# First batch's output projection in the first loop; shared expert in units of 128 features and 512 tokens, with the router's chain set between them

## The edit

The output projection, residual and statistics of the first batch are placed at fixed steps of the first loop's fifth to seventh group, with PSUM banks of the ring. The shared expert's weights, tokens and hidden rows are each split into a high part (type fp32r) and a low part (the rest, fp32r too), and each product becomes three (high by high, high by low, low by high). It is worked in 8 units of 128 features by 512 tokens, whose up product leaves the features on the partitions, so that the hidden rows need no transposes. GpSimd splits the weights in the loop, ScalarE and VectorE split tokens and hidden rows. The router's product, ranks, slots and gated rows are set between units; the gated rows are made by ScalarE, tile by tile, and no longer by one VectorE instruction. The warming matmuls ahead of the router are gone. The stacked queries and keys are laid out by batch, so that the first batch's room is free for the split weights halfway through the loop. In the diff, c is the batch and f the block of features of a unit.

```diff
+        with ExitStack() as only_b:
+            made = sets(only_b, [
+                ("SX_high1", 0, [KD, S]), ("SX_low1", 1024, [KD, S]), ("SH_high", 27648, [2, S]), ("SH_low", 28672, [2, S]),
+                ("WS_high", 29696, [W0_SLOT]), ("WS_low", 29696 + W0_SLOT, [W0_SLOT]),
+                ("SX_high0", 35840, [KD, S]), ("SX_low0", 36864, [KD, S])])
+        SX_HL = [[made[f"SX_{n}{c}"] for n in HL] for c in range(B)]
+        SH_HL, WS_HL = ([made[f"{v}_{n}"] for n in HL] for v in ("SH", "WS"))
...
+        WITHIN = {(4, 1): ("turned", 0), (4, 3): ("turned", 1), (5, 1): ("projected", 0), (5, 3): ("projected", 1)}
+        STATS_AT = (6, 1)
...
+            if (G, j) in WITHIN:
+                RING.append(WITHIN[G, j])
...
             pool.wait_ge(sem("b_routing"), SLOTS)
-            pool.wait_ge(sem("b_top_gate"), GATED)
             for t in range(TT):
+                if t % QT == 0:
+                    pool.wait_ge(sem("b_top_gate"), GATE + t + QT)
...
-            pe_transpose_tokens(pe, X, "x_ready", lambda t: t + 1, batches=(0,))
-            keep_warm(4, 14)
-            pe_transpose_tokens(pe, X, "x_ready", lambda t: t + 1, batches=(1,))
-            keep_warm(4, 4)
...
+            def route():
+
+                pe.wait_ge(sem("route_in"), 32)
+                pe.wait_ge(sem("xT_ready"), 3)
+                for t in range(TT):
+                    for k in range(KD):
+                        ins = nc.tensor.matmul(PS[:, 6, t * E0:(t + 1) * E0], XT[:, k, t * P:(t + 1) * P], rw0[:, k, :],
+                                               start=k == 0, stop=k == KD - 1)
+                ins.then_inc(sem("b_routing"), 1)
+
+            def shared_up(n):
+
+                c, f, p = n // 4, n % 4, n % 2
+                if f == 0:
+                    pe.wait_ge(sem("sx_low"), c + 1)
+                if n == 0:
+                    pe.wait_ge(sem("ws_low"), 2)
+                for g in range(2):
+                    wait(pe, sem("b_silu" if g == 0 else "b_h"), n - 1)
+                    for at, (w, x) in enumerate(PRODUCTS):
+                        for k in range(KD):
+                            col = (k * 2 + g) * F0 + f * P
+                            ins = nc.tensor.matmul(PS[:, 2 * g + p, :], WS_HL[w][:, col:col + P], SX_HL[c][x][:, k, :],
+                                                   start=at == 0 and k == 0, stop=at == 2 and k == KD - 1)
+                    ins.then_inc(sem("b_gate" if g == 0 else "b_up"), 1)
+
+            def shared_down(n):
+
+                c, f, p = n // 4, n % 4, n % 2
+                pe.wait_ge(sem("b_ht"), n + 1)
+                if f == 0:
+                    wait(pe, sem("b_y"), QT * c)
+                for i in range(QT):
+                    for at, (h, w) in enumerate(PRODUCTS):
+                        col = KD * 2 * F0 + f * D
+                        ins = nc.tensor.matmul(PS[:, 4 + i // 2, i % 2 * D:(i % 2 + 1) * D],
+                                               SH_HL[h][:, p, i * P:(i + 1) * P], WS_HL[w][:, col:col + D],
+                                               start=f == 0 and i % 2 == 0 and at == 0, stop=f == 3 and at == 2,
+                                               skip_group_check=True)
+                ins.then_inc(sem("b_down"), 1)
...
+            shared_up(0)
+            shared_up(1)
+            pe_transpose_tokens(pe, X, "x_ready", lambda t: t + 1, batches=(1,), bank=4)
+            route()
+            shared_down(0)
+            for n in range(2, TT):
+                shared_up(n)
+                if n == 2:
...
-            pe.wait_ge(sem("w_shared0"), 32)
-            stream(pe, step)
+                shared_down(n - 1)
+            turn_x(TT, 0, TT // 2)
+            shared_down(TT - 1)
+            stream(pe, step, start=TT)
...
+            def copy_xT(nth, c, bank):
+
+                act.wait_ge(sem("tokens_turned"), nth)
+                nc.scalar.activation(XT[:, :, c * S:(c + 1) * S], PS[:, bank:bank + 2, :], ACT.Copy)\
+                    .then_inc(sem("xT_ready"), 1)
...
+            def x_high(c):
+
+                act.wait_ge(sem("xT_ready"), c + 2)
+                if c == 1:
+                    act.wait_ge(sem("ws_low"), 2)
+                nc.scalar.activation(SX_HL[c][0][:, :, :], XT[:, :, c * S:(c + 1) * S], ACT.Copy).then_inc(sem("sx_high"), 1)
...
+            def silu(n):
+
+                act.wait_ge(sem("b_gate"), n + 1)
+                wait(act, sem("b_h"), n - 1)
+                nc.scalar.activation(SG[:, n % 2, :], PS[:, n % 2, :], ACT.Silu).then_inc(sem("b_silu"), 1)
+
+            def h_high(n):
+
+                act.wait_ge(sem("b_h"), n + 1)
+                wait(act, sem("b_down"), n - 1)
+                nc.scalar.activation(SH_HL[0][:, n % 2, :], HB[:, n % 2, :], ACT.Copy).then_inc(sem("b_hturned"), 1)
+
+            def gate_rows(c):
+
+                act.wait_ge(sem("b_top_gate"), GATE)
+                for t in range(QT * c, QT * (c + 1)):
+                    nc.scalar.activation(XS0[:, t, :], X[:, t, :], ACT.Copy, scale=gate[:, t:t + 1])\
+                        .then_inc(sem("b_top_gate"), 1)
+
+            act.wait_ge(sem("eps_set"), 2)
+            load_table(ACT.Sqrt)
+            root(0)
+            copy_xT(1, 1, 2)
+            copy_xT(2, 0, 0)
+            x_high(0)
+            root(1)
+            silu(0)
+            silu(1)
+            h_high(0)
+            copy_xT(3, 1, 6)
+            h_high(1)
+            x_high(1)
+            silu(2)
+            h_high(2)
             act.wait_ge(sem("b_routing"), TOP1)
             nc.scalar.activation(en[:, :], mx[:, :, 0], ACT.Exp, scale=-1.0).then_inc(sem("b_top_gate"), 1)
+            for n in range(3, TT):
+                silu(n)
+                h_high(n)
+                if n - 3 < B:
+                    gate_rows(n - 3)
...
+            def x_low(c):
+
+                dve.wait_ge(sem("sx_high"), c + 1)
+                nc.vector.tensor_tensor(SX_HL[c][1][:, :, :], XT[:, :, c * S:(c + 1) * S], SX_HL[c][0][:, :, :].bitcast(F32),
+                                        ALU.subtract).then_inc(sem("sx_low"), 1)
+
+            def h_product(n):
+
+                dve.wait_ge(sem("b_silu"), n + 1)
+                dve.wait_ge(sem("b_up"), n + 1)
+                wait(dve, sem("b_hturned"), n - 1)
+                wait(dve, sem("b_ht"), n - 1)
+                nc.vector.tensor_tensor(HB[:, n % 2, :], SG[:, n % 2, :], PS[:, 2 + n % 2, :], ALU.mult)\
+                    .then_inc(sem("b_h"), 1)
+
+            def h_low(n):
+
+                dve.wait_ge(sem("b_hturned"), n + 1)
+                nc.vector.tensor_tensor(SH_HL[1][:, n % 2, :], HB[:, n % 2, :], SH_HL[0][:, n % 2, :].bitcast(F32),
+                                        ALU.subtract).then_inc(sem("b_ht"), 1)
+
+            def add_shared(c):
+
+                dve.wait_ge(sem("b_down"), QT * (c + 1))
+                dve.wait_ge(sem("b_top_gate"), GATE + QT * (c + 1))
+                for i in range(QT):
+                    nc.vector.tensor_tensor(X[:, QT * c + i, :], X[:, QT * c + i, :],
+                                            PS[:, 4 + i // 2, i % 2 * D:(i % 2 + 1) * D], ALU.add).then_inc(sem("b_y"), 1)
...
+            row_norm(dve, own, 1, 0)
+            x_low(0)
+            for half in range(2):
+                tiles = slice(QT + 2 * half, QT + 2 * half + 2)
+                dve.wait_ge(sem("a_proj"), half + 1)
+                own.step(nc.vector.tensor_tensor(R[:, tiles, :], PS[:, 6 + half, :].rearrange("p (t n) -> p t n", t=2),
+                                                 X[:, tiles, :], ALU.add))
+            own.wait()
+            row_stats(dve, own, 1)
+            row_norm(dve, own, 1, 1)
+            h_product(0)
+            h_product(1)
+            h_low(0)
+            h_low(1)
+            top_expert()
+            x_low(1)
+            for n in range(2, TT):
+                h_product(n)
+                if n == QT:
+                    add_shared(0)
+                h_low(n)
+                if n == 2:
+                    count_rows()
+                    top_gate()
+                if n == 3:
                     find_slots()
...
+            copy_xit(TT, 0, TT // 2)
+            add_shared(1)
+            stream(dve, step, start=TT)
...
+            def split_shared(words, low):
+
+                if not low:
+                    nc.gpsimd.tensor_copy(WS_HL[0][:, words], A[:, words]).then_inc(sem("ws_high"), 1)
+                    return
+                pool.wait_ge(sem("ws_high"), 1)
+                nc.gpsimd.tensor_tensor(WS_HL[1][:, words], A[:, words], WS_HL[0][:, words].bitcast(F32), ALU.subtract)\
+                    .then_inc(sem("ws_low"), 1)
+
+            for k in range(2, 6):
                 move_maxima(pool, k)
+            pool.wait_ge(sem("a_exp"), 32)
+            pool.wait_ge(sem("w_shared0"), 32)
+            split_shared(slice(0, W0_SLOT), False)
+            move_maxima(pool, 6)
```

(164 more changed lines are left out.)

47 lines of the change are left out of this document (12 added, 35 removed).

## What the kernel has to compute

```python
def _L0_attn_ref(x, wq, bq, wk, bk, wv, bv, wo, bo):
    ...
    out = jnp.einsum('bhqk,bhkd->bhqd', attn, v)
    out = out.transpose(0, 2, 1, 3).reshape(B, S, D)
    return out @ wo + bo
def _moe_forward(hidden_states, router_w, w_gate_up, w_down, shared_gate_up, shared_down, top_k=K):
    ...                                   # B, S, D, F, E, K = 2, 512, 256, 512, 8, 1
    router_logits = x @ router_w.T
    topk_vals, topk_ids = jax.lax.top_k(router_logits, top_k)
    gate = jax.nn.sigmoid(topk_vals.astype(jnp.float32)).astype(x.dtype)
    xs = (x[:, None, :] * gate[:, :, None]).reshape(-1, d)
    ...                                   # each row of xs through its expert: routed
    shared = _silu_mul(x @ shared_gate_up) @ shared_down
    return (routed + shared).reshape(b, s, d)
...
x = _layernorm(x + _L0_attn_ref(x, ...), axis=-1)
x = _layernorm(x + _L0_ffn_ref(x, ...), axis=-1)
```

## Baseline

| what | value |
| --- | --- |
| median of 3 runs | 1049.23 us |
| the profiled execution, its own time | 1045.45 us |
| its span in the profile | 1043.6 us |
| TensorE matmul busy | 961.6 us (92%), 5575 instructions |
| VectorE busy | 618.4 us (59%) |
| ScalarE busy | 405.4 us (39%) |
| GpSimd busy | 299.6 us (29%) |
| granted TensorE clock, mean | 0.98 |
| first loop, shared and routed experts, and the start of the next norm | 0 to 311 us of the span |

### Its profile

The page is one execution under the profiler, slowest core; times in us unless marked ns, Lnnn a source line. Parts: engine busy times, 40 slices in busy tenths (PEclk is TensorE's granted clock), DMA queues, the critical chain, the costliest instruction groups (busy, mean ns, idle before and its releaser), DMA issues. The chain is left out here.

```text
span 1043.6 us, 15874 instructions
## 1 busy us (share of the span) xinstructions
PE 961.6 (92%) x5575; PEld 709.9 (68%) x5576; DVE 618.4 (59%) x1314; ACT 405.4 (39%) x850; POOL 299.6 (29%) x399
## 2 busy tenths in 40 slices
PE   9789899999759998799999999999997799999994
PEld 4445556666524555588888888888886678888883
DVE  4777171222154577777777778777776565454455
ACT  4256622121216133455455555454554232222222
POOL 4421002000050434144333433343314033433320
PEclk9999999999979999999999999999999899999998
DMA  7845551011131000111111111111011034333411
GB/s 220 256 127 183 206 182 51 20 46 41 49 135 46 1 2 31 37 45 42 41 42 41 41 61 62 42 41 41 12 41 41 20 106 130 106 106 120 122 46 41
DMA packets 40787, 78.90 MB, mean 76 GB/s; under 512 B 5976, under 2 KB 25576, under 8 KB 40648
## 3 DMA queue, kind: packets, MB, share of 16 engines
q1 hardware_dynamic: 35880, 67.98, 19.9%
q0 software_dynamic: 3024, 8.31, 2.5%
q10 hardware_dynamic: 1808, 1.62, 0.6%
HBM read 68.60 MB, written 9.24 MB: 75 GB/s over the span
## 5 line engine op out<-in xcount | busy, mean ns | idle before, releaser
L1647 POOL CAST WP_high<-A 128x256 fp32r<-128x256 f32 x128 | 53.0, 414 | 239.1 <-DVE rinv L1433 230.9
L1333 ACT ACTIVATE A<-PS,negmax 128x128 f32<-128x128 f32 (+3 forms) x128 | 67.6, 528 | 129.7 <-DVE negmax L1427 129.7
L1649 POOL TENSOR_TENSOR WP_low<-A,WP_high 128x256 fp32r<-128x256 f32 x128 | 98.6, 771 | 10.2
L1538 ACT ACTIVATE A<-PS 128x512 f32<-128x512 f32 x50 | 29.8, 598 | 143.3 <-PE PS L1578 143.3
L1720 DVE TENSOR_TENSOR A<-PS,A 128x512 f32<-128x512 f32 x44 | 30.4, 691 | 84.9 <-PE PS L1578 80.8
L1578 PE MATMUL PS<-XT_high,W_high 128*128 128x512 f32 x200 | 78.7, 394 | 0.0
L1578 PE MATMUL PS<-XT_high,W_low 128*128 128x512 f32 x200 | 78.5, 393 | 0.0
L1578 PE MATMUL PS<-XT_low,W_high 128*128 128x512 f32 x200 | 78.4, 392 | 0.0
L1436 DVE TENSOR_SCALAR A<-A,rinv 128x128 f32<-128x128 f32 (+3 forms) x128 | 74.8, 584 | 4.5
L1671 POOL CAST W_high<-A 128x768 fp32r<-128x768 f32 x25 | 29.9, 1196 | 139.7 <-PE PS L1590 126.9
L1194 PE MATMUL PS<-ident,A 128*128 128x128 f32 x320 | 59.0, 283 | 11.4 <-DVE A L1436 11.3
(11 more groups left out here) (282 smaller groups left out, 2572.4 us busy)
## 6 DMA issues: line engine op xcount, KB each, us to landing
A<-in_w_qkv SPq DMA_DIRECT2D x16, 768.0 KB, 4.5
A<-in_w_chunks SPq DMA_DIRECT2D x25, 384.0 KB, 3.2
A<-in_L_w_gate_up SPq DMA_DIRECT2D x8, 1024.0 KB, 5.0
A<-in_L_w_down SPq DMA_DIRECT2D x8, 512.0 KB, 6.6
A<-in_w_o SPq DMA_DIRECT2D x16, 256.0 KB, 2.6
A<-cw_rows SPq DMA_DIRECT2D x8, 512.0 KB, 4.2
qk_parts<-A SPq DMA_DIRECT2D x8, 384.0 KB, 3.2
A<-qk_parts SPq DMA_DIRECT2D x18, 128.0 KB, 5.9
```

What stands on the lines that cost most here:

```text
L1333: nc.scalar.activation(PB1[:, N % 4, 0:w], PS[:, N % 2, 0:w], ACT.Exp, bias=negmax[:, N % 8:N % 8 + 1], accum_out=rowsum[:, N % 8:N % 8 + ...
L1647: nc.gpsimd.tensor_copy(WP[m % 2][0][:, half], raw).then_inc(sem("d_w_high"), 1)
L1649: nc.gpsimd.tensor_tensor(WP[m % 2][1][:, half], raw, WP[m % 2][0][:, half].bitcast(F32), ALU.subtract)\
```

## Expected

The prediction took TensorE to set the pace around the change. It summed 14 us from the shared expert plus 6 from the filled gap less 5 of new costs to 15 us, and forecast 1035 us, 1028 to 1042 in 8 cases of 10.

## Timing with the edit

Faster: a run takes 1.0% less time than it did.

| | before | after |
| --- | --- | --- |
| median | 1048.95 us (4 runs) | 1037.56 us (4 runs, 1036.03 to 1040.03) |
| ratio after to before | | 0.9896, 95% interval 0.9870 to 0.9923 |
| profiled execution, its span | 1043.6 us | 1036.5 us |
| TensorE matmul busy | 961.6 us | 953.5 us |
| granted TensorE clock, mean | 0.98 | 0.968 |

The kernel is 11.4 us faster. The two profiled executions differ by less, 7.1 us, because that of before lies 3.5 us under its median and that of after 0.8 us over its own.

What follows compares the result with a forecast made beforehand.

Steps and rivals of the forecast that it cites:

- a gain of 14 us from the shared expert: Shared expert's stretch on TensorE: some 47 us before, 33 us after with three rounded-type products replacing each fp32 product.
- 6 from the filled wait: Gap of 11.8 us between projection and shared expert: two up units fill the norm wait, gaining about 6 us.
- a charge of 5: New costs: 2 us for the chain before the routed part, 3 us for table loads and a lowered clock.
- a unit would take 4.1 us: Shared expert: twelve 512-column and twelve 256-column products make one unit of 4.1 us; eight units take 33 us.
- the lowered clock and the table loads would take back 3: Exponential and Silu table loads between units, and a lowered clock behind the router's narrow products, cost 3 us.
- half of the projection would only move into the loop: Half the projection with its transposes goes into a loop where TensorE has hardly any room, so no gain there.
- the chain through ranks, slots and scatter would end with the units, for 2 us: Start of the routed part, some 15 us sooner: the chain ends about when the shared units do; charged 2 us.
- The strongest way to a slower kernel: Waits between units keep TensorE at half clock through the shared stretch, ending near 1068 us; slower given chance 0.04.

## Afterwards

### Why the prediction was right, and where a step of it missed

The forecast was 1035 us (1028 to 1042): a gain of 14 us from the shared expert, 6 from the filled wait, and a charge of 5. The kernel after takes 1037.56 us, in the range and 2.6 us above the likeliest case. (The stated terms sum to 15 us, which from 1049.2 would be 1034.)

The main cause of the gain is that TensorE spends fewer us on the shared expert, because one fp32 product became three of the rounded type fp32r, worked in units of 128 features by 512 tokens; the smaller cause is that the first batch's projection and statistics, moved into the loop, fill the wait for the norm. With the products alone put back to fp32 in the same units, the kernel took 1046.9 us, 9.3 more; with the first batch alone put back behind the loop it took 1043.6, 6.0 more; with both back it took 1049.9, against 1048.9 for the kernel before (ratio 0.9973 to 1.0027). Counted from that last kernel, the products alone bring 6.3 us and the placement alone 3.0. No run shows what the splits cost, or what the other parts of the change bring one by one.

- That a unit would take 4.1 us: right, it takes 4.18. Two fp32r products of 512 columns pass in 0.457 us, 0.229 each, and one of 256 columns in 0.12. The fp32 up product's four matmuls passed in 3.43 us, 0.86 each. The Trainium skill, "TensorE: Matmul & The Clock Gate", section "Back-to-back issue gap", gives columns over 2.4 GHz plus 2.5 ns as the gap of an isolated matmul, some 216 ns for 512 columns, and about 131 ns a matmul for a stream of weight loads and matmuls. The trace is within 6% of the first and not near the second, though these products are such a stream (115 matmuls and 113 weight loads from 160 to 180 us): 229 ns. The same section of the Trainium skill gives columns over 1.2 GHz for the lower clock, by which I estimate 427 ns, and the trace agrees: 0.85 us for two behind the router. The Trainium skill, "FP8 and Floating Point Precision", section "TensorE Precision Notes", says that true fp32 makes four passes through the array; the measured 0.86 against 0.229 us, 3.8 times as long, agrees with it.
- That the shared expert would gain 14 us, and that the lowered clock and the table loads would take back 3: 1.1 us too much in all. The estimate put 47 us before against 33 after. In the trace after, TensorE works 36.3 us on the units (137.83 to 143.40, 150.10 to 156.68, 157.05 to 179.62 and 180.82 to 182.4), since a down product took 2.71 us and not 1.5 and an up product 3.87 and not 2.75 at the lowered clock behind the router. That leaves 10.7 us, and the router's product takes 0.8 more (4.53 against 3.71), as the clock fell inside it: 9.9 us, where 14 less 3 is 11. The down and the up product at the lowered clock (1.2 and 1.1 us) and the router's 0.8 come to 3.1 us, about the charge.
- That the filled wait would gain 6 us, and half of the projection would only move into the loop: the loop did grow by 3.9 us, as forecast, but the two traces show 4.5 us and not 6. Before, 22.62 us lay between the loop's last transposes and the first shared product; after, 8.38 do, the loop is 3.89 longer, and the transposes and the router between the units take 6.70 (143.40 to 150.10), together 18.97. The difference is 3.65, or 4.5 without the router's 0.8 that is counted above. Some 1.1 us of what is missing is lower clock in the transposes ahead of the first unit: the kernel with fp32 products, the same up to there and at full clock in them, reaches its first unit 45.54 us behind the common point and not 46.63 (the common point is a move by GpSimd in the loop, ahead of all that was changed, from which I count in every trace). The 6.0 us of the kernel with the first batch put back agree with the forecast in part by luck: 4.2 us of it are a later first unit, but 2.7 are lower clock in the first two units of its trace; alone the placement brought 3.0.
- That the chain through ranks, slots and scatter would end with the units, for 2 us: right in kind, 1.0 us too much. TensorE waited 1.01 us for the first gathered rows, which were loaded from 178.48 us.
- The step that failed is the sum of the costs: it has no term at all for the seam between the units and the routed part. Before, the shared and routed tiles were one stream, and while VectorE copied the next tile's transposed rows TensorE still had transposes and a down product of the tiles before. Now the routed stream starts empty, and TensorE waits 1.69 and 1.24 us for those copies ahead of its second and third tile, 2.9 us that the trace before does not have at this place. The three kernels in which one or both parts were put back have the same waits (1.85 and 1.25, 1.72 and 1.28, 1.69 and 1.25 us). The cost is read from the traces, and no run took the seam away.

Summed from the common point to the last routed product, these steps give 9.9 + 4.5 - 1.0 - 2.9 = 10.5 us, where the forecast had 11 + 6 - 2 = 15; the traces show 9.6, and 0.9 stays unassigned. So the seam, left at nothing, is the largest miss, and the wait ahead of the shared expert, taken at 6, the second. The medians' gain is 11.4 us, 1.8 more than the two traced executions have here; why is not shown, and that much of the forecast's nearness to the measured time is luck.

The strongest way to a slower kernel, half clock through the whole shared stretch, did not come: in the shared stretch the clock was at its lower level only from about 148 to 155 us, and at 1.00 from 160 to 180.

### What to carry to other kernels

Price a product in passes of TensorE at the measured pace: three fp32r products of 512 columns took 0.69 us here and one fp32 product 0.86. That pays as long as the splits fit on engines with room: in the trace after, no wait of TensorE between the loop and the routed part ended on a split. When a stream is cut in two, count the pipeline's refill at the seam, since the waits that the old neighbour hid come back. A wait for a norm can be filled by work on data that is ready, even where work must move into a full loop for it at its own price: here 3.9 us more in the loop brought the first shared product 4.2 us forward (46.63 us behind the common point against 50.84).

### What the runs showed of the hardware that was not expected

GpSimd cast 3072 words per partition to fp32r in 2.76 us, 0.9 ns a word, and subtracted 1536 in 3.46, 2.3 ns a word, where its casts of 256 words in a later stage of the same trace take 0.416 us in the mean, 1.6 ns a word, and its subtractions of 256 words 0.771 us, 3.0 ns a word. An estimate from these four figures is 0.2 us for each instruction and 0.83 ns a word for the cast, 2.1 for the subtraction. By it 768 words would take 0.84 and 1.85 us. The subtractions of that size in the last stage do (1.88 in the mean); of the casts the fastest does (0.825), but their mean is 1.20, and no run shows why.

TensorE's granted clock fell while the engine was busy. In the trace before, it was busy in all of the three us from 143 to 146, up to 145.69 with the router's 8-column products, and the clock fell in the next. Two lines of that trace:

```profile
145.00:146.00 1.00, 1.00 (x9) 0.96 (x9) 0.13 (x1) 0.00 (x0) 0.00 (x0) 1.00 1.02 406
146.00:147.00 1.00, 1.00 (x2) 0.34 (x1) 0.93 (x12) 0.00 (x0) 0.00 (x0) 0.53 1.08 382
```

Nor did the same work always meet the same clock. Behind the loop the kernel after and the one with fp32 products do the same work with the same waits of 0.72 and 0.90 us up to the first unit, but the clock fell to its lower level between 131 and 135 us in the one and stayed at 1.00 there in the other. A wait of 3.46 us behind the same work ended at 0.50 with the first batch alone put back, and at 1.00 with both parts put back.
